# A gated feed-forward layer with LoRA behind a causal convolution: no zero product in the first gate and up bank, and half of the next block's gate products ahead of the first block's LoRA products

### Which function is being tuned?

```python
def lora_add(base, inp, A, B):
    Ab = A[layer_idx][lora_indices]
    Bb = B[layer_idx][lora_indices]
    t = jnp.einsum('bri,bni->bnr', Ab, inp)
    return base + jnp.einsum('bor,bnr->bno', Bb, t) * SCALE
gate = lora_add(jnp.einsum('bnh,fh->bnf', x, W_gate), x, A_gate, B_gate)   # H = 512, F = 1376
up = lora_add(jnp.einsum('bnh,fh->bnf', x, W_up), x, A_up, B_up)
act = jax.nn.silu(gate) * up
down = lora_add(jnp.einsum('bnf,hf->bnh', act, W_down), act, A_down, B_down)
```

### Which lines change?

Before, each of block 0's two banks got a product of zeros over its 32 spare rows that closed the accumulation there, and with it the signal that the spare rows are full. Now the last of the weight products closes the whole bank, and the LoRA products go on accumulating in rows 0 to 95 of the closed bank. In the turn, the first two of the four chunks of block 1's gate product (six matmuls) stand between lora_out and block 0's LoRA products, and the other two behind these. The first tile already had all of block 1's gate product there and keeps its order. The tile of zeros and its clearing on GpSimd are gone.

```diff
-            self.nothing = sb("nothing", [1, tok], mybir.dt.bfloat16)
...
-        self.CLEARED = 3 if stacked else 0
+        self.CLEARED = 2 if stacked else 0
...
-            pool.memset(self.nothing[:, :], 0.0).then_inc(sem("cleared"), 1)
...
-        def weights_part(t, fc, m):
-
-            s, bank = fc % 2, take(t, ("gu"[m], fc))[:, 0:tok]
-            for k in range(KC):
+        def weights_part(t, fc, m, chunks=range(KC)):
+
+            s, bank = fc % 2, (take if 0 in chunks else self.bank)(t, ("gu"[m], fc))[:, 0:tok]
+            for k in chunks:
                 part = slice(m * L + k * P, m * L + (k + 1) * P)
                 last = product(bank, (self.wgs_hi[:, s, part], self.wgs_lo[:, s, part]),
-                               (self.xT_hi[:, k, :], self.xT_lo[:, k, :]), k == 0, False)
-            if self.stacked and fc == 0:
-
-                last = pe.matmul(bank[SHORT:P, :], self.nothing[0:1, 0:SPARE], self.nothing[0:1, 0:tok],
-                                 start=False, stop=True)
+                               (self.xT_hi[:, k, :], self.xT_lo[:, k, :]), k == 0,
+                               self.stacked and fc == 0 and k == KC - 1)
             return last
...
                     last = pe.matmul(bank[0:n, :], self.b[m][o][:, first:first + n], low[:, 0, :],
-                                     start=False, stop=o == 1)
+                                     start=False, stop=o == 1, skip_group_check=fc == 0)
...
             lora_out(t)
+
+            pe.wait_ge(sem("wg_ready"), FC * (t + 1) + split_place(1) + 1)
+            weights_part(t + 1, 1, 0, range(KC // 2))
             for m in range(2):
                 lora_part(t + 1, 0, m)
-            gate_up(t + 1, 1)
+            weights_part(t + 1, 1, 0, range(KC // 2, KC))
+            lora_part(t + 1, 1, 0)
+            weights_part(t + 1, 1, 1)
+            lora_part(t + 1, 1, 1)
```

### Where does the old version spend its time?

How to read it: one execution, slowest core, us unless ns; L and a number is a source line. 1 busy time by engine, 2 the same in 40 slices (tenths; PEclk the granted TensorE clock), 3 DMA queues, 4 the chain that set the end, 5 groups by cost and what they waited for, 6 DMA issues and landing times.

```text
span 1081.9 us, 12976 instructions
## 1 busy us (share of the span) xinstructions
PE 1038.2 (96%) x4843; PEld 856.7 (79%) x4843; DVE 540.9 (50%) x725; ACT 417.6 (39%) x638; POOL 68.7 (6%) x62
## 2 busy tenths in 40 slices
PE   3669999999999999999999999999999999999997
PEld 3566888878887888878887888878888788878886
DVE  6876344464445544473445644374444645354333
ACT  4655333353225332353334533254233543244231
POOL 3600000000000000000000100001000100000000
PEclk9898999999999999999999999999999999999999
DMA  5921010020000200020100200010100201000001
GB/s 177 231 64 36 1 40 1 1 78 14 25 0 0 78 19 19 0 78 0 39 0 0 78 19 19 0 48 29 39 0 0 78 1 38 0 0 40 1 1 39
DMA packets 23172, 35.94 MB, mean 33 GB/s; under 512 B 4046, under 2 KB 11018, under 8 KB 22122
## 3 DMA queue, kind: packets, MB, share of 16 engines
q1 hardware_dynamic: 23146, 35.62, 10.8%
HBM read 27.14 MB, written 8.47 MB: 33 GB/s over the span
## 4 chain that ended last, share of the span: by engine, by line
PE 92%; DVE 3%; DMA 2%; ACT 1%; issue 0%; SPq 0%; DVEq 0%; ACTq 0%
PE ring L1242 17%; PE ring L1243 17%; PE ring L1244 17%; PE ring L1311 8%; PE down L1242 7%; PE down L1243 7%; PE down L1244 7%; PE td L1243 2%; PE td L1244 2%; PE td L1242 2%; PE ring L1272 1%; PE down L1366 1%; PE ring L1259 1%; DMA stage<-in_L_cond_W_gate 1%; DVE b L805 1%
## 5 line engine op out<-in xcount | busy, mean ns | idle before, releaser
L1242 PE MATMUL ring<-xT_hi,wgs_hi 128*128 128x512 f32 x704 | 278.3, 395 | 0.6 <-DVE silu L1082 0.6
L1243 PE MATMUL ring<-xT_lo,wgs_hi 128*128 128x512 f32 x704 | 274.6, 390 | 0.0
L1244 PE MATMUL ring<-xT_hi,wgs_lo 128*128 128x512 f32 x704 | 274.2, 389 | 0.0
L1082 DVE TENSOR_TENSOR silu<-silu,ring 128x512 f32<-128x512 f32 (+1 forms) x88 | 60.5, 687 | 259.0 <-PE ring L1311 257.5
L673 ACT CAST act_hi<-silu 128x512 fp32r<-128x512 f32 (+1 forms) x88 | 54.6, 620 | 264.6 <-DVE silu L1082 264.6
L1242 PEld LDWEIGHTS ring<-xT_hi,wgs_hi 128*128 128x128 f32 x704 | 132.6, 188 | 30.2 <-issue 2.0
L1244 PEld LDWEIGHTS ring<-xT_hi,wgs_lo 128*128 128x128 f32 x704 | 132.1, 188 | 28.1
L1243 PEld LDWEIGHTS ring<-xT_lo,wgs_hi 128*128 128x128 f32 x704 | 132.3, 188 | 26.5
L1242 PE MATMUL down<-wds_hi,act_hi 128*128 128x512 f32 (+1 forms) x352 | 138.5, 394 | 0.0
L1243 PE MATMUL down<-wds_lo,act_hi 128*128 128x512 f32 (+1 forms) x352 | 137.3, 390 | 0.0
L1244 PE MATMUL down<-wds_hi,act_lo 128*128 128x512 f32 (+1 forms) x352 | 137.2, 390 | 0.0
(11 more groups left out here) (186 smaller groups left out, 1176.1 us busy)
## 6 DMA issues: line engine op xcount, KB each, us to landing
toep<-kernel_rows SPq DMA_DIRECT2D x32, 256.0 KB, 3.8
x_in<-in_x SPq DMA_DIRECT2D x28, 256.0 KB, 3.4
out_x<-resid SPq DMA_DIRECT2D x7, 1024.0 KB, 4.5
stage<-in_L_cond_W_gate SPq DMA_DIRECT2D x10, 256.0 KB, 4.0
stage<-in_L_cond_W_up SPq DMA_DIRECT2D x10, 256.0 KB, 4.5
stage<-in_L_cond_W_down SPq DMA_DIRECT2D x10, 256.0 KB, 5.1
resid<-in_x SPq DMA_DIRECT2D x1, 1024.0 KB, 7.3
out_x<-resid SPq DMA_DIRECT2D x4, 256.0 KB, 2.2
```

What stands on the lines that cost most here:

```text
L1082: dve.tensor_tensor(silu, silu, self.bank(t, ("u", fc))[0:rows, 0:tok], ALU.mult)\
L1242: pe.matmul(out, lh, rh, start=start, stop=False)
L1243: pe.matmul(out, lh, rl, start=False, stop=False)
L1244: return pe.matmul(out, ll, rh, start=False, stop=stop)
```

### How long did it take before?

| what | before |
|---|---|
| median of three runs | 1085.85 us |
| profiled execution: time, span | 1083.73 us, 1081.9 us |
| TensorE (PE) busy | 1038.2 us, 96% |
| VectorE (DVE) busy | 540.9 us, 50% |
| ScalarE (ACT) busy | 417.6 us, 39% |
| share of PE in the chain that ended last | 92% |
| mean granted TensorE clock | 0.987 |

### What did the forecast say?

VectorE's chain, taken as fixed, was to limit TensorE's gain at block 1's up product: seven turns give 3.9 us and the first tile 0.6, together 4.5 us less, so 1081.3 us, range 1079.0 to 1083.8.

### Faster or slower?

Change in run time: -0.49%.

The kernel took 1079.95 us, the median of six runs (1077.17 to 1081.98), against 1085.33 us for the kernel before in the same series: a ratio of 0.9951 (95% interval 0.9934 to 0.9968), which is 5.3 us less (3.5 to 7.2).

A forecast was written before the change was run, and what follows sets the result against it.

The forecast's parts named there:

- a zero product costs 0.50 us: At the turn between tiles, 0.97 us pass around a zero product where two ordinary steps take 0.47; one costs 0.50 us.
- the 8.0 predicted: Over the whole kernel, sixteen zero products at 0.50 us: 8.0 us would go if TensorE alone set the end.
- the ordinary step taken off: At the turn, TensorE issues 512-column products at 0.234 us each, from (227.89 - 223.44) / 19.
- the slack at block 1's up product: VectorE frees the bank at 227.17 and TensorE came at 227.89, so only 0.72 us of slack per turn.
- TensorE waits 0.3 to 0.5 us: At block 1's up product, TensorE would wait about 0.3 to 0.5 us for VectorE's multiplication, whose chain stays fixed.
- restarts slowly by 0.11: In each turn, a slow restart takes 0.11 us off the gain of about 0.66 us.
- the 1.0 predicted: At block 1's up product, TensorE would arrive 1.0 us earlier in each turn.
- a turn gains 0.55 us: Each turn gains about 0.66 us less a slow restart of 0.11, so 0.55 us; seven turns 3.9 us.
- the first tile 0.6: In the first tile TensorE already waited 0.63 us, but part of VectorE's chain follows the second zero product: 0.6 us gained.
- the new order only fills a wait: In the turn, six gate products moved ahead of the LoRA products fill the wait for their input, adding no work.
- the way to a slower kernel: Later LoRA products delay SiLU and VectorE's multiplication by over a microsecond a turn: about 1090 us; chance of slower 0.04.

### Why was the prediction right, and which of its sizes were off?

**The main cause.** The change takes 1.13 us of TensorE's time (two zero products) out of each turn, the stretch between tiles from lora_in (the products of the input with the adapters' first factors) to block 1's first up product. The new order lets TensorE run through the wait at block 0's LoRA products that would have eaten it. But the up product comes only 0.64 us earlier, because VectorE frees the bank for it, by block 0's multiplication, at a fixed distance behind lora_in, and TensorE now waits there; with the slow restart behind that wait 0.51 us a tile are left. The kernel went from 1085.33 to 1079.95 us, 0.9951 (0.9934 to 0.9968). A turn fell from 15.62 to 14.98 us; without zero products in the old order it stayed at 15.63 (0.9988 in time), in the new order with the zero products kept it was 15.53 (0.9985), and with VectorE's residual additions put behind the multiplication as well it fell to 14.40 (0.9912). So neither half of the change is worth much alone, and the rest of the gain lay behind VectorE's additions.

**Predicted: a zero product costs 0.50 us.** The mechanism was right, the size low. With the same order and no wait in either kernel, the turn with two zero products took 15.53 us and the one without 14.40 us: 0.57 us each, and by this price 16 x 1.13 / 2 = 9.0 us for sixteen (an estimate) rather than the 8.0 predicted. The first turn shows the same directly: from the last product of block 0's gate to the last of its up, twelve products on, 218.29 - 214.99 = 3.30 us passed before the change (the first row ends that stretch) and 214.76 - 212.04 = 2.72 after it (the second), 0.58 less.

```profile
218.29 0.39 PE L1244 MATMUL ring<-xT_hi,wgs_lo 128*128 128x512 f32 x1
...
214.76 0.39 PE L1241 MATMUL ring<-xT_hi,wgs_lo 128*128 128x512 f32 x1
```

The price was read from the product before a zero product to the second one behind it. That left out that the next steps are slow too (215.96 to 216.20 to 216.44, 0.24 us each), and the ordinary step taken off, 0.234 us, was a mean over 19 steps that holds a slow one at the LoRA products (0.29 us, from 224.14 to 224.43); the undisturbed step is 2.72 / 12 = 0.227. In the trace before, the weight load of the zero product shows the stop on either side:

```profile
215.30 0.09 PEld L1299 LDWEIGHTS ring<-nothing 1*32 1x32 bf16 x1 [0.35 <-issue]
215.62 0.19 PEld L1242 LDWEIGHTS ring<-xT_hi,wgs_hi 128*128 128x128 f32 x1 [0.23 <-issue]
...
215.96 0.19 PEld L1244 LDWEIGHTS ring<-xT_hi,wgs_lo 128*128 128x128 f32 x1
216.20 0.19 PEld L1242 LDWEIGHTS ring<-xT_hi,wgs_hi 128*128 128x128 f32 x1
```

Elsewhere in the stream a weight load runs ahead under the product before it (the two at 215.96 and 216.20 start with that product); here the load waits 0.35 us, and the one behind it 0.23 us. The Trainium skill, "TensorEngine Tiling (Array Packing)", section "Key Properties", says that a change of tiling mode drains the engine. The trace agrees with that as far as the stops go, but the zero product differed from its neighbours in its type (bf16) as well as in its tile (1 x 32), and no run took the two apart.

**Predicted: TensorE alone does not set the end, as the slack at block 1's up product is 0.72 us a turn.** Right, and it is the step that carried the sum: as long as the removed time is more than the slack, its size does not enter, so the low price of a zero product did no harm. The multiplication started 14.23 us behind lora_in's last product before the change and 14.25 us after; the up product started 0.06 us after its end, with a wait of 0.42 us that was not there before. The Trainium skill, "Perfetto Trace Analysis", section "Tensor Engine Instruction (MATMUL, LD_WEIGHTS)", says that VectorE and ScalarE work strictly in order. The trace agrees: SiLU had been done for 1.3 us (221.66 + 0.60 on ScalarE, against 223.55) when the multiplication began, directly behind the four additions of 2.48 us. With the additions put behind it, it started 13.15 us after lora_in and TensorE's wait was gone.

**Predicted: TensorE waits 0.3 to 0.5 us, and restarts slowly by 0.11.** The idle time is 0.40 to 0.42 us in all seven turns. But by the steps between starts the wait costs more: 0.82 us from the LoRA product to the up product in place of 0.23, so 0.59, above the range given; the idle time in the trace is counted from a modelled end of the product before. TensorE could come 15.62 - 14.40 = 1.22 us earlier, not the 1.0 predicted, and gained 0.64 of it by that product. The sum goes by the slack and does not use the wait. The restart, 224.62 - 224.28 = 0.34 us against 0.23, is as predicted.

**Predicted: a turn gains 0.55 us, seven 3.9, the first tile 0.6; 4.5 us in all.** From one turn to the next the distance fell from 124.71 to 124.20 us (means of six), 0.51; the first tile gained 0.54 us. The reason given for the first tile, that part of VectorE's work there follows the second zero product, shows in the trace before, where the mask of the up bank's spare rows waited for it:

```profile
98.09 0.69 DVE L994 TENSOR_TENSOR low_f<-ring,lora_mask 32x512 f32<-32x512 f32 x1 [0.96 <-PE ring L1299]
```

After the change it does not wait, and the multiplication there starts 10.46 us behind lora_in in place of 11.01. (With the zero products removed in the old order the first tile gained only 0.20 us, as VectorE began that work 0.34 us later in that trace.) From the first lora_in to the last lora_out product the trace shows 4.08 us less. Of the 5.3 us by the ratio the other 1.2 lie within its interval (3.5 to 7.2) and are not shown to come from the change: the time ahead of the first lora_in scatters from 88.87 to 92.19 us over six traces, by more than that.

**Predicted: the new order only fills a wait for the LoRA products' input and adds no work.** Right, and more is shown than was claimed: without that order the removed products give nothing in a turn. The up LoRA product then starts 0.06 us after VectorE's merge, which ends 11.82 us behind lora_in, and everything after it stands where it stood.

**Predicted as the way to a slower kernel: the LoRA products, six later, hold back SiLU and with it the multiplication.** In the change they hold back neither: SiLU starts 221.66 - 209.30 = 12.36 us behind lora_in, against 12.33 before. The first half of it did come about with the order alone changed and the zero products kept: SiLU started 13.43 us behind lora_in, 1.1 us later, and ended only 0.21 us ahead of the multiplication, which still started at 14.23. So the danger was near, and what kept it away in the change was that the LoRA products come earlier by the two zero products. SiLU in the kernel before:

```profile
224.60 0.59 ACT L667 ACTIVATE silu<-ring 96x512 f32<-96x512 f32 x1
```

### What carries over to other kernels?

Where two engines run side by side with a slack of under a microsecond, price a removed instruction by the slack at the next place where the engines meet, not by its own length: sixteen products worth an estimated 9.0 us of TensorE's time gave 4.1 us here, none of it in a turn without the new order, and 9.3 us from the first lora_in to the end once VectorE's queue was reordered too. Read the other engine's chain as a distance from its last input; if that stays, the engine you lighten will wait. And take the cost of an odd matmul from the starts around it, over several products, not from its length in the trace.

### What did the runs show of the hardware that was not expected?

A product of one row with 32 columns of weights, bf16, amid a stream of full fp32 products costs 0.57 us, two and a half times a full product's step of 0.23 us. And the accumulation over rows 0 to 95 of a bank that had been closed over all 128 rows goes on at the ordinary step (0.23 us between the starts of block 0's LoRA products after the change, as between the first two of them in the kernel before), so no cost of closing and continuing is seen.
